# B's diagonals laid out in DRAM and fetched by transfers, and the input products taken time by time

## The diff under test

B's columns are copied by ScalarE to `b_s` and sent to a DRAM tensor `dgx` that was zeroed once: each row of 16 values lands at a pitch of 512 elements. Reading `dgx` back at a pitch of 496 puts each time's 16 values at its own place along the diagonal; eight transfers of 64 KB for each half of a phase bring them to `dg`, which now holds [time, state] in place of [state, time]. The zero blocks of `dg` are set once. The builds on VectorE and the mask are gone. TensorE takes its 256 columns time by time, four states side by side, and writes each group of four into PSUM at a stride of 64 elements, so that `dbu` is the same as before. The columns of B for phase 0 are made six steps earlier (step 35 in place of 41). In SyncE's order, the store of the output is split in two, the new transfers are put in, and the load of the next tile's activations stands ahead of the transfers `both_halves(b + 1, 0, 1)`.

```diff
@@ -541,7 +541,7 @@
-N_CONSTS = 37 + 128 // TQ
+N_CONSTS = 37
@@ -560,9 +560,11 @@
 L_LOG, L_SUMS, L_U = 1, (3, 5), 4
 SUM_COLS = TOK // 2
 S_ZSILU = 38
-S_BT = {6: 1, 41: 0}
-
-BUILD = {20: (0, 0), 21: (0, 2), 22: (0, 1), 23: (0, 3), 25: (1, 0), 26: (1, 2), 27: (1, 1), 28: (1, 3)}
+S_BT = {6: 1, 35: 0}
+
+DIAG_ROWS = 16
+DIAG_PITCH = 512
+DIAG_PAD = 256
 
 S_YE = [11, 15, 20, 21, 27, 30]
 AHEAD, LAG = 4, 6
@@ -585,7 +587,6 @@
-        mask_q = sb("mask_q", [128, TQ])
@@ -635,7 +636,8 @@
         dd = sb("dd", [128, 2, TOK])
         dl = sb("dl", [128, NJ, 4, TOK])
         du_t = sb("du_t", [128, NJ, TOK])
-        dg = sb("dg", [128, 2, 4, NS * TQ])
+        dg = sb("dg", [128, 2, 4, TQ * NS])
+        b_s = sb("b_s", [128, 8, NS])
         cc = sb("cc", [128, 2, 2, STEP])
 
         state = sb("state", [128, NSLOT, TW, MG * WPX])
@@ -645,6 +647,7 @@
+        dgx = nc.dram_tensor("dgx", (8, 129 * DIAG_PITCH), F32, kind="Internal").ap()
@@ -668,9 +671,11 @@
-
-        (bt_ready, dg_done, dbu_ready, da_done, scan_done, hc_done, ysum_done, ye_done) = [
-            sem(n + "_1") for n in "bt_ready dg_done dbu_ready da_done scan_done hc_done ysum_done ye_done".split()]
+        dg_cleared, dg_out = sem("dg_cleared"), sem("dg_out")
+        dg_in = [sem(f"dg_in{h}") for h in range(2)]
+
+        (bt_ready, bs_done, dbu_ready, da_done, scan_done, hc_done, ysum_done, ye_done) = [
+            sem(n + "_1") for n in "bt_ready bs_done dbu_ready da_done scan_done hc_done ysum_done ye_done".split()]
@@ -679,6 +684,7 @@
         DUPS = NG * 16
         CDS = 2 * 2 * 16
         CCS = NG * 16
+        DGS = 128 // DIAG_ROWS * 16
         STORES = TW * 16
 
         def later(t):
@@ -799,6 +805,9 @@
                             sp.dma_start(dlx[f, j].rearrange("p (w t) -> p w t", t=WPX)[:, :, 0:1],
                                          resets[:].unsqueeze(2)).then_inc(resets_in, 16)
                 sp.wait_ge(resets_in, 2 * NJ * 16)
+                zeros = dg[:].rearrange("p h k x -> p (h k x)")[:, 0:8 * 129 * DIAG_PITCH // 128]
+                sp.dma_start(dgx.rearrange("k x -> (k x)").rearrange("(p y) -> p y", p=128), zeros).then_inc(dg_cleared, 16)
+                sp.wait_ge(dg_cleared, 16)
 
                 def load_act(T):
                     src = act_d[:, bass.ds(T * TOK, TOK)]
@@ -813,11 +822,12 @@
                     src = base_d[:, bass.ds(T * TOK, TOK)]
                     sp.dma_start(res[:], src).then_inc(base_in, 16)
 
-                def store(b):
+                def store(b, part):
                     T = b - 1
+                    own = range(TW // 2 * part, TW // 2 * part + TW // 2)
                     view = out.rearrange("b c (y i) (x j) -> b y x c i j", i=CS, j=CS)
                     places = []
-                    for w in range(TW):
+                    for w in own:
                         n = T * TW + w
                         img, rest = n // WPI, n % WPI
                         y, xx = rest // NWX, rest % NWX
@@ -827,7 +837,7 @@
                             places.append(view[bass.ds(img, 1), bass.ds(y, 1), bass.ds(xx, 1)].rearrange(
                                 "b y x c i j -> (b y x c) i j"))
                     sp.wait_ge(pp_read, uses_before(b, "yout") + 1)
-                    for w, dst in enumerate(places):
+                    for w, dst in zip(own, places):
                         sp.dma_start(dst, res[:, w * WPX:w * WPX + WPX].rearrange("c (i j) -> c i j", j=CS)
                                      ).then_inc(stored, 16)
 
@@ -880,36 +890,68 @@
                         sp.dma_start(cc[JC * g:JC * g + JC, h, :, :].rearrange("p s (w x) -> p (s w) x", w=WPS),
                                      src.unsqueeze(0).broadcast_to([JC, TW, MG * WPX])).then_inc(cc_in[h], 16)
 
+                def b_rows_out(T, f):
+
+                    phase = T * 2 + f
+                    sp.wait_ge(bs_done, phase + 1)
+                    spots = dgx[:, DIAG_PAD:DIAG_PAD + 128 * DIAG_PITCH].rearrange("k (p x) -> p k x", x=DIAG_PITCH)
+                    sp.dma_start(spots[:, :, 0:NS], b_s[:]).then_inc(dg_out, 16)
+
+                def diagonals(T, f, h):
+
+                    phase = T * 2 + f
+                    if later(phase):
+                        sp.wait_ge(dbu_ready, phase * (SPP * INPUTS) + (LAST_STEP[h] + 2 - SPP) * INPUTS)
+                    sp.wait_ge(dg_out, phase * 16 + 16)
+                    wide = DIAG_ROWS * NS
+                    for q in range(128 // DIAG_ROWS):
+                        first = DIAG_PAD + q * DIAG_ROWS * DIAG_PITCH
+                        lines = dgx[4 * h:4 * h + 4, first:first + DIAG_ROWS * (DIAG_PITCH - NS)].rearrange(
+                            "k (r x) -> r k x", x=DIAG_PITCH - NS)
+                        col = q * DIAG_ROWS % TQ * NS
+                        sp.dma_start(dg[DIAG_ROWS * q:DIAG_ROWS * q + DIAG_ROWS, h, :, col:col + wide],
+                                     lines[:, :, 0:wide]).then_inc(dg_in[h], 16)
+
                 def body(b):
                     if has(b):
+                        diagonals(b, 0, 1)
                         c_rows(b, 0, 1)
                     if has(b - 1):
                         load_base(b)
                     if has(b):
                         both_halves(b, 0, 2)
                         both_halves(b, 1, 0)
+                        b_rows_out(b, 1)
                     if has(b + 1):
                         shift_rows(b)
                     if has(b):
                         both_halves(b, 1, 1)
+                        diagonals(b, 1, 0)
                         c_rows(b, 1, 0)
                         both_halves(b, 1, 2)
+                        diagonals(b, 1, 1)
                         c_rows(b, 1, 1)
                     if has(b + 1):
                         c_out(b, 0)
                         c_out(b, 1)
+                        b_rows_out(b + 1, 0)
                         both_halves(b + 1, 0, 0)
                     if has(b - 1):
-                        store(b)
+                        store(b, 0)
+                    if has(b + 1):
+                        diagonals(b + 1, 0, 0)
+                    if has(b - 1):
+                        store(b, 1)
                     if has(b + 1):
                         c_rows(b + 1, 0, 0)
-                        both_halves(b + 1, 0, 1)
                     if has(b + 2):
                         if has(b - 1):
                             sp.wait_ge(stored, b * STORES)
                         else:
                             sp.wait_ge(pp_ready, uses_before(b, "cen") + 1)
                         load_act(b + 2)
+                    if has(b + 1):
+                        both_halves(b + 1, 0, 1)
 
                 load_act(0)
                 body(-1)
@@ -930,7 +972,7 @@
 
                 n = 0
                 for buf, v in ((dt_l, 0.0), (xp_l, 0.0), (out_l, 0.0), (center, -1.0 / C), (mean, 1.0 / C),
-                               (eye3, 0.0), (ident, 0.0), (mask, 0.0), (mask_q, 0.0), (pick_b, 0.0), (one_row, 0.0), (eps1, LNEPS),
+                               (eye3, 0.0), (ident, 0.0), (mask, 0.0), (dg, 0.0), (pick_b, 0.0), (one_row, 0.0), (eps1, LNEPS),
                                (ones, 1.0), (resets, RESET), (minus, 0.0), (xs, 0.0), (yf, 0.0),
                                (zi, 0.0), (mean_y, 1.0 / DN), (skip_l, 0.0)):
                     nc.gpsimd.memset(buf[:], v).then_inc(consts, 1)
@@ -954,9 +996,6 @@
-                    if i < WPX * 2 // TQ:
-                        fill_diag(mask_q[:], -TQ * i, [[-1, TQ]]).then_inc(consts, 1)
-                        n += 1
@@ -1044,7 +1083,7 @@
                         if not (isinstance(T, int) and T == 0 and p < 2):
                             pe.wait_ge(scan_done, T * STEPS1 + p - 1)
                         if p % SPP // 2 in (0, 2):
-                            pe.wait_ge(dg_done, phase * 8 + 4 * h + 2 * s + 2)
+                            pe.wait_ge(dg_in[h], phase * DGS + DGS)
                         if p % SPP % 8 == 0:
                             pe.wait_ge(pp_read, turned_by(T, f, j) + 1)
                         pe.sem_inc(inputs_due, 1)
@@ -1055,9 +1094,9 @@
                                 dst = dbu[p % 2][JC * g:JC * g + JC, TOK * v + 256 * k:TOK * v + 256 * k + 256].rearrange(
                                     "p (m t) -> p m t", t=WPX)
                                 col = 128 * (2 * k + s) + JB * h + JC * (J % 2)
-                                last = nc.tensor.matmul(dst[:, :, TQ * e:TQ * e + TQ], du_t[its, j, col:col + JC],
-                                                        dg[its, h, 2 * k + s, MG * TQ * g:MG * TQ * g + MG * TQ].rearrange(
-                                                            "p (m t) -> p m t", t=TQ), start=True, stop=True)
+                                by_time = dg[its, h, 2 * k + s, :].rearrange("p (t n) -> p t n", n=NS)
```

(36 more changed lines are left out.)

## The program it belongs to

```python
x = _L0_conv_ref(x, ...)   # 7x7 depthwise convolution, layer norm, MLP with GELU, residual
# layer 1, on windows of 8 x 8 pixels; L = 64 times, Dn = 192, N = 16 states, K = 4 directions
h = x_act in windows
xz = _ln(h) @ in_proj_w
xc, z = jnp.split(xz, 2, axis=-1)
xc = silu(depthwise 3x3(xc) + conv_b)
x0 = xc.reshape(Bc, DN, L)
x1 = xc.transpose(0, 1, 3, 2).reshape(Bc, DN, L)
xs = jnp.stack([x0, x1, x0[:, :, ::-1], x1[:, :, ::-1]], axis=1)
x_dbl = jnp.einsum('bkdl,kcd->bkcl', xs, x_proj_w)
dts, Bs, Cs = x_dbl[:, :, :DT_R], x_dbl[:, :, DT_R:DT_R + N], x_dbl[:, :, DT_R + N:]
delta = softplus(einsum('bkrl,kdr->bkdl', dts, dt_w) + dt_b)
A = -jnp.exp(A_logs)

def step(h, inp):
    u_l, d_l, B_l, C_l = inp
    dA = jnp.exp(d_l[..., None] * A)
    h = h * dA + (d_l * u_l)[..., None] * B_l[:, :, None, :]
    y = jnp.einsum('bkdn,bkn->bkd', h, C_l)
    return (h, y)

# y of the four directions summed, + D * xs, _ln, * silu(z), @ out_proj_w
return x + alpha * xv
```

## The kernel as it stood

| | |
|---|---|
| measured, median of 3 | 30381.55 us |
| span of the profiled execution | 30366.3 us |
| PE (TensorE) busy | 28362.2 us, 93% |
| DVE (VectorE) busy | 27712.9 us, 91% |
| POOL (GpSimd) busy | 24944.8 us, 82% |
| ACT (ScalarE) busy | 24382.5 us, 80% |
| chain that ended last | PE 54%, ACT 13%, DVE 10%, issue 8%, DMA 3% |
| DMA moved | 3039.73 MB, 100 GB/s |

### Profiler output for the unedited kernel

How to read it: one execution, slowest core, us unless ns; L and a number is a source line. 1 busy time by engine, 2 the same in 40 slices (tenths; PEclk the granted TensorE clock), 3 DMA queues, 4 the chain that set the end, 5 groups by cost and what they waited for, 6 DMA issues and landing times.

```text
span 30366.3 us, 995916 instructions
## 1 busy us (share of the span) xinstructions
PE 28362.2 (93%) x406126; PEld 12071.6 (40%) x406126; DVE 27712.9 (91%) x18511; ACT 24382.5 (80%) x39002; POOL 24944.8 (82%) x7411
## 2 busy tenths in 40 slices
PE   8999799999999999999999999999999999999998
PEld 2333344444444444444444444444444444444443
DVE  7888799999999999999999999999999999999998
ACT  4555688888888888888888888888888888888887
POOL 0000599999999999999999999999999999999998
PEclk9999999999999999999999999999999999999999
DMA  3333455555545555555555555555555555555554
GB/s 84 90 87 90 82 101 103 100 103 101 104 100 105 100 104 101 104 101 105 100 104 101 103 101 104 101 103 101 104 101 104 101 103 100 105 101 104 100 104 92
DMA packets 4881853, 3039.73 MB, mean 100 GB/s; under 512 B 3395312, under 2 KB 4198256, under 8 KB 4856880
## 3 DMA queue, kind: packets, MB, share of 16 engines
q1 hardware_dynamic: 4869824, 2905.98, 48.1%
q0 software_dynamic: 8560, 77.41, 0.8%
HBM read 2325.71 MB, written 444.78 MB: 91 GB/s over the span
## 4 chain that ended last, share of the span: by engine, by line
PE 54%; ACT 13%; DVE 10%; issue 8%; DMA 3%; SPq 1%; POOL 1%; DVEq 0%; ACTq 0%; POOLq 0%
PE dbu L1058 21%; PE pp L1153 10%; PE yb L1077 9%; DVE state L1512 6%; ACT state L1284 4%; DVE dg L1502 2%; PE pp L1146 2%; DMA xa<-act_d 2%; PE pp L1126 2%; PE pp L1134 1%; PE pp L1115 1%; PE pp L1182 1%; PE pp L1160 1%; PE pp L1135 1%; DMA dlx<-dd 1%
## 5 line engine op out<-in xcount | busy, mean ns | idle before, releaser
L1512 DVE TENSOR_TENSOR_SCAN state<-state,dbu 128x1024 f32<-128x1024 f32 x9408 | 21088.7, 2273 | 1825.8 <-PE dbu L1058 1768.1
L976 POOL TENSOR_TENSOR state<-state,cc 128x2048 f32<-128x2048 f32 x4704 | 21339.9, 4565 | 248.2 <-DVE state L1512 122.9
L1284 ACT ACTIVATE state<-dl,a_neg 128x512 f32<-128x512 f32 x18816 | 12325.3, 712 | 16.5 <-PE yb L1077 4.9
L1058 PE MATMUL dbu<-dg,du_t 64*32 64x256 f32 x301056 | 10226.5, 382 | 646.0 <-DVE state L1512 381.9
L1058 PEld LDWEIGHTS dbu<-dg,du_t 64*32 64x32 f32 x301056 | 4857.0, 106 | 6707.2 <-issue 5568.0
L1077 PE MATMUL yb<-state,mask 128*32 128x512 f32 x37632 | 5031.0, 607 | 5.8 <-POOL state L976 4.6
L1502 DVE TENSOR_TENSOR dg<-b_t,mask_q 128x1024 f32<-128x1024 f32 x3136 | 3759.5, 1199 | 53.0 <-PE b_t L1094 53.0
L984 POOL TENSOR_TENSOR dd<-sp_r,sp_w 128x512 f32<-128x512 f32 x1176 | 1507.0, 1281 | 1834.1 <-ACT sp_w L1372 1833.4
L1372 ACT ACTIVATE sp_w<-pp 128x256 f32<-128x256 f32 x2352 | 903.7, 384 | 2042.9 <-PE pp L1153 2039.8
L230 POOL DMA_DIRECT2D act_d<-acted x32 | 16.2, 507 | 3075.4 <-DVE mixed L501 2784.0
L1153 PE MATMUL pp<-sp_a,minus 128*128 128x256 f32 x4704 | 1650.0, 432 | 466.0 <-ACT ye L1312 263.3
(11 more groups left out here) (176 smaller groups left out, 27557.6 us busy)
## 6 DMA issues: line engine op xcount, KB each, us to landing
dl<-dlx SPq DMA_DIRECT2D x4704, 256.0 KB, 4.7
cc<-cd SPq DMA_DIRECT2D x3136, 256.0 KB, 5.4
dlx<-dd SPq DMA_DIRECT2D x1176, 252.0 KB, 3.2
shifted<-in_x SPq DMA_DIRECT2D x384, 392.0 KB, 12.6
xs<-ye SPq DMA_DIRECT2D x1176, 112.0 KB, 6.0
xs<-ye SPq DMA_DIRECT2D x588, 128.0 KB, 5.9
image<-in_x SPq DMA_DIRECT2D x32, 1176.0 KB, 24.2
act_d<-acted POOLq DMA_DIRECT2D x32, 1176.0 KB, 6.7
```

The source lines that it names most:

```text
L976: nc.gpsimd.tensor_tensor(its, its, cc[:, h, :, :].rearrange("p s x -> p (s x)"), ALU.mult).then_inc(hc_done, 1)
L1058: last = nc.tensor.matmul(dst[:, :, TQ * e:TQ * e + TQ], du_t[its, j, col:col + JC], dg[its, h, 2 * k + s, MG * TQ * g:MG * TQ * g + MG * ...
L1284: nc.scalar.activation(state[:, slot, :, m * WPX:m * WPX + WPX].rearrange("p (q k) t -> p q k t", k=2), by_place(dl[:, J // 2, 2 * h + J % ...
L1512: nc.vector.tensor_tensor_scan(its, its, dbu[p % 2][:], 0.0, ALU.mult, ALU.add).then_inc(scan_done, 1)
```

## Forecast, written ahead of the run

The prediction took TensorE's 1271 us of work as the floor of a 1360 us stretch. Of the 89 us between, it estimated 50 saved, 990 us over the second layer's 27.0 ms, giving 29400 us, range 28800 to 31500.

## Timing with the edit

New time over old: 1.1035, so slower.

The changed kernel takes 33541.96 us (median of 3, 33516.08 to 33542.26) against 30381.55 us: a ratio of 1.1035, 95% interval 1.1016 to 1.1055, so 3160 us slower. The profiled execution spans 33540.1 us.

A forecast was written before the change was run, and what follows sets the result against it.

The forecast's parts named there:

- have some five steps between the last use of a diagonal and the next, so I count nothing for them: Fetches of B's diagonals, 2 MB a tile beside some 14 MB: room enough between uses, so no cost was counted.
- A DMA share of 0.52: DMA engines in the second layer before the change; the new transfers were to raise the share to about 0.6.
- The way named for "slower": Input products, 514 of 1360 us: strided PSUM writes a third slower add 170 us, kernel 32700 us; slower given 0.27.
- VectorE's 190.6 us in 1360: The 16 diagonal builds a tile leave VectorE, 1261 to about 1070 us; TensorE's floor of 1271 allows only 89 us.
- 50 of 1360 us, 3.7% of layer 1: Estimated gain in the second layer's stretch, equal to 990 us of its 27.0 ms.
- the waits that it names: TensorE's waits in 1360 us: 18.9 for VectorE's scan, 6.2 for its builds, 11 to 15 for xa, the activations.
- the sum: TensorE's waits for VectorE and xa taken off the stretch, estimated at 50 us of 1360; most ScalarE waits stay.

## Review

### Why the prediction was wrong

**The main cause.** The kernel became 3160 us slower because B's diagonals reach TensorE late: SyncE issues their fetches behind transfers that wait for GpSimd, up to 18.6 us after the buffer is free in the tile looked at. With the same transfers, only three of the four sets of fetches moved ahead of those waits, the kernel took 30506.6 us and 3035 us of the loss came back. Without the fetches it took 30231 us.

**The step that failed: the new transfers "have some five steps between the last use of a diagonal and the next, so I count nothing for them".** The five steps are there: about 14 us at 2.9 us a step, of which the last use itself takes 1.1. But a fetch takes some 9 us from the first issue until TensorE goes on (18045.66 to 18054.83), so SyncE may be only some 4 us late. It was 3.9, 8.2, 8.9 and 18.6 us late with the four sets of the stretch looked at, and TensorE paused 0, 3.7, 4.5 and 7.3 us for them. The order of SyncE's queue decides that, and it was not followed: ahead of the fetches stand step-size transfers, each of which waits for GpSimd and then 3.3 us for a round trip. These waits are not new (in 8000 us SyncE stood 2423 us at those for GpSimd in the kernel before, 2145 in the changed one); new is that TensorE needs soon what is queued behind them. A DMA share of 0.52 says that there is room for the bytes, not that they are asked for in time. TensorE's idle time a tile rises from 8.8 to 18.6 us.

**What the step also lacked: the clock.** In the longest pause the granted clock falls to 0.50, the 1.2 GHz level, and the set of input products behind it takes 1.96 us in place of 1.09. TensorE's busy time for the same matmuls rises from 129.1 to 135.3 us a tile. So of 15.9 us a tile 9.8 are waiting and 6.2 slower matmuls. The Trainium skill, "TensorE: Matmul & The Clock Gate", section "HAM oscillation — how this bites in real kernels", describes this pattern, matmuls that start at half rate behind a wait for DMA; this trace agrees, with 0.50 from 18052 to 18060 us, at the end of the pause of 7.3 us and behind it.

**The way named for "slower" was another one.** The prediction took a slow PSUM write at a stride of 64 elements for the strongest way to a loss, a third more on the input products (by its own terms some 32760 us, where it says 32700). It did not happen: a record of these matmuls has a median of 376 ns in the traces before and after, and in the kernel with the new order of transfers, writing neighbouring elements gave 30529.5 us (4 runs) against 30506.6 with the gap (5 runs). The Trainium skill, "PSUM — Partial Sum Buffer", section "Specifications (TRN2)", says that any non-contiguous access pattern slows matmuls significantly. The measurement decides: these float32 matmuls, with reads in groups of four neighbouring values and writes 64 elements apart, are not slowed.

**The gain was mis-sized too.** The prediction rightly held that VectorE's 190.6 us in 1360 would not all come back, because TensorE and GpSimd are as full. It then took 50 of 1360 us, 3.7% of layer 1, by taking away the waits for VectorE and for the activations; the waits that it names come to 36 to 40 us, and nothing stands behind the rest. With the builds left out of the kernel before, and nothing added, the kernel took 30097.9 us: 284 us less, some 1% of layer 1. TensorE's waits for VectorE fell there from 147 to 14 us in 8000, and a new wait of 82 us for ScalarE's squares of y took their place: TensorE arrives earlier and waits for the next partner. In the run without fetches TensorE's waits for VectorE fell from 147 to 26 us in 8000 and the one for the activations from 63 to nothing, but the waits for ScalarE on the shared bank grew: 82 us new for the squares of y, 42 more for the copy of the turned inputs. TensorE's idle time fell only from 8.8 to 7.5 us a tile (438 us over 58.4 tiles, counted by 1402 GpSimd products at 24 a tile). The weak point of the sum is that waits were subtracted as if they were independent.

**What the change costs beside the lateness.** The kernel with the fetches in a better order is still 0.4% slower than before, and 275 us above the one run without fetches. Its DMA share is 0.60 against 0.51, and in 8000 us GpSimd waits 114 us for the transfers of the C rows against 26, ScalarE 73 us for those of the step sizes against none, and TensorE 41 us more behind VectorE's normalisation. This points to transfers that land later; whether all 275 us come from the load on the DMA engines or some from the order that is left was not separated.

Something else in the change costs as well. Without fetches, but with the rest of the change, the kernel took 133 us more than the kernel before with only the builds left out, although TensorE's wait for the activations is gone. TensorE waits longer for the copy of the turned inputs (1.06 us a time against 0.34, in the traces of all kernels with the change), the granted clock often falls to 0.50 behind that wait and the next, and TensorE is busy 129.4 us a tile against 128.9: by an estimate from these two, some 100 of the 133 us. Which part of the change delays the copy is open.

### What to carry to other kernels

When work moves from an engine to transfers, follow the issuing queue: list for each new transfer the earliest time at which it may start, every wait that stands ahead of it in that queue, and the time from first issue to last landing; average DMA load says nothing of it. A wait taken off an engine that runs in step with others is worth at most the distance to the next wait; before a large rewrite, leave the work out and measure that ceiling, here 1.0% for the builds (the earlier load of the activations is not in it). Count a pause of TensorE at more than its length, for the clock can fall in it: here 9.8 us of waiting a tile came with 6.2 us of slower matmuls.

### What the runs showed of the hardware

- A float32 matmul of 64 rows by 256 columns that writes PSUM at a stride of 64 elements and reads groups of four neighbouring values takes as long as with neighbouring elements: a median of 376 ns per record in both, and 0.08% between whole kernels (30506.6 and 30529.5 us).
- Behind pauses of TensorE of 3.7, 4.5 and 7.3 us the granted clock was 0.50 for some microseconds of full work, and a set of input products took 1.92 to 1.96 us; behind pauses of 2.3 and 3.1 us in the next two tiles it took 1.10. But in the kernel without fetches two waits of 1.06 and 0.85 us, with one pair of matmuls between them, were followed by 0.50 too, where 0.34 and 0.85 us in the kernel before left it at 1.00. The length of one pause alone does not decide it.
- GpSimd's products did not change with VectorE's load: 4566 ns each with the builds on VectorE (1261 us busy in 1360), 4552 without them in the run without fetches and 4560 in the kernel before with the builds left out.
